# A DLRM tower on one core: 32-column sample products, 128-element Z copies, and an unrolled tile loop

## The chip, the cores and the metric

The kernel runs on one core of one Trainium2 chip. The metric is device time in microseconds: the median of the runs of one program. The core's engines are named as in the profile: PE (TensorE; PEld is its weight load), DVE (VectorE), ACT (ScalarE), POOL (GpSimd) and SP (SyncE, which here only issues DMAs).

## What is computed

The batch has 512 samples. Each has a dense vector of 128 numbers and 26 ids, and each id picks one row of 128 numbers from a table of its own. The kernel forms all inner products among these 27 vectors, puts the dense vector in front and behind, and runs a three-layer perceptron:

```
e  = stack([tbl_f[ids[:, f]] for f in range(26)], axis=1)     # [512, 26, 128]
sd = einsum('bfd,bd->bf', e, dense)                            # dense with each
ss = einsum('bfd,bgd->bfg', e, e); pairs = ss[:, iu, ju]       # upper triangle, 325
h  = concatenate([dense, sd, pairs, dense], axis=1)            # 607 columns
h  = maximum(h @ W_top1 + b_top1, 0)                           # 512
h  = maximum(h @ W_top2 + b_top2, 0)                           # 256
y  = h @ W_top3                                                # 1
```

## The kernel before

The batch is cut into four tiles of 128 samples. All arithmetic is in fp32, except the selection in the set-up, which uses fp32r.

**Set-up.** Of the 26 tables, seven of the smallest (1,000 rows) are not gathered: they are loaded whole (`table`, `load_table`, L256), and for each (u = 0 to 6, called a pick) a one-hot matrix of the ids is made by DVE (L395) and ACT (L464, L468), and PE multiplies table by one-hot (L613, L617, a high and a low part of the table). This gives the vectors of all 512 samples, already transposed, in `mlp`. ACT keeps them in `picked` (`keep_picked`, L473), and copies one tile's 128 columns into `vecsT` (`place_picked`, L438). The other 19 tables are gathered by POOL, one indirect DMA for a table and tile (L301), in six groups of four, four, four, four, three and one vectors (`GROUPS`; group 0 holds the dense vector as its first). PE transposes them (L523), and DVE (even groups) and ACT (odd groups) copy them from PSUM into `vecsT` (L323 to L331). `SETUP_GROUPS` says behind which pick a group of tile 0 is transposed; its last gathered vector, group 5, comes with group 4 behind pick 5.

**The tile loop** (L416, L496, L636: `Fori` over pairs of tiles, the two of a pair written out as s = 0, 1, so all the tiles' buffers are doubled and not fourfold). For a tile:

1. `products` (L532). `vecsT` holds 32 columns for a sample: its 27 vectors, three of them again, and two zeros. PE takes four samples at a time: weights are all 128 columns, the moving operand their 4 x 27 columns. Of the 128 x 108 result only the four diagonal blocks (32 x 27 each) are wanted. Each fp32 matmul stands in the trace as two passes, each a weight load and a matmul. The tile's 32 such matmuls come as four chunks (`NCH`) of 32 samples, each chunk in one of three pairs of PSUM banks.
2. The Z copies (`fill`, L338 to L355). For a chunk, DVE takes the blocks of the samples 0 and 1 of each four, ACT those of 2 and 3. For each block there are four copies of four columns for all 32 rows and four for the upper rows (`QUADS`), so 16 copies a chunk and engine, each of 32 elements a partition, 64 a tile. They lay the products out as `Z`, four slices of 128 x 128.
3. `layer1` (L554): 16 matmuls of Wz with Z (L562) once all Z copies are done. The dense part (`dense_layer1`, L526) runs before, in two halves. Then relu to `h1`, `layer2` (L568), relu to `h2`, `layer3` (L579), and a copy to `y` (L413).
4. In between stand the next tile's transposes: groups 0, 1 and 2 right behind `products` (L640), 3, 4 and 5 between the halves of layer 2 (L649 to L655), and `layer3` of a tile only within the next tile (L644). Their PSUM banks are those of chunks that have been copied.

## Time and profile before

| what | value |
|---|---|
| median of 3 runs | 148.07 us (147.6 to 149.17) |
| span of the profiled execution | 146.0 us |
| set-up, to the first sample product | 0 to 44.0 us |
| tile 0, to tile 1's first sample product | 25.75 us |
| tile 1 | 23.42 us |
| tile 2 | 25.09 us |
| tile 3 with the output | 27.7 us |

The profile gives one execution its span, from its first to its last instruction. The time of that execution outside the span isn't listed apart: the median of the runs is 2.07 us above the span. A share of busy time is over the whole span. The chain is the work that ended last, followed back from the end.

### The profile page before, as it was taken

To read this page: it belongs to the slowest core of one execution; us is meant where nothing else is said; L and a number is where in the kernel's file an instruction comes from. 1 tells how busy PE (TensorE), PEld (TensorE's weight loads), DVE (VectorE), ACT (ScalarE), POOL (GpSimd) and SP (SyncE) were. 2 spreads that over 40 slices of the span, in tenths; PEclk is the share of its full clock that TensorE was granted. 3 is DMA by queue.
4 is the path that set the end of the run, shared out by engine and by line. 5 is a ranking of instruction groups with operands and counts; after the bars stand their busy time and mean duration, and the time that the engine had idled before them with its cause. 6 is when DMAs were issued, how large, how long until landed. Compare 5 with 4: busy or idle time off the path is not lost.

```text
span 146.0 us, 2624 instructions
## 1 busy us (share of the span) xinstructions
PE 114.6 (79%) x700; PEld 98.5 (68%) x700; DVE 98.2 (67%) x370; ACT 101.1 (69%) x366; POOL 82.3 (56%) x84
## 2 busy tenths in 40 slices
PE   2639999999799944599994489996589999506994
PEld 1327677887579934499994269995459999403992
DVE  6159987999903999922399993289996129999011
ACT  5087799986954999923499996189997319998011
POOL 4787888888877777777777777777720000000000
PEclk9999999999999995559999779999555999985579
DMA  1566657544336521111221111111110000000000
GB/s 43 162 165 157 152 171 226 175 157 144 102 102 170 156 69 54 56 54 54 77 57 46 48 54 54 54 54 54 54 36 0 0 0 0 0 0 0 0 0 1
DMA packets 5601, 10.79 MB, mean 74 GB/s; under 512 B 2008, under 2 KB 3040, under 8 KB 5544
## 3 DMA queue, kind: packets, MB, share of 16 engines
q0 software_dynamic: 2432, 4.99, 14.4%
q1 hardware_dynamic: 3160, 5.70, 11.1%
q8 instruction: 3, 0.05, 0.1%
q14 instruction: 6, 0.05, 0.1%
HBM read 10.68 MB, written 0.00 MB: 73 GB/s over the span
## 4 chain that ended last, share of the span: by engine, by line
DVE 33%; PE 31%; POOL 16%; issue 11%; DMA 6%; ACT 1%; DVEq 0%; ACTq 0%
DVE Z L344 33%; POOL vecs L301 16%; PE mlp L562 15%; PE gram L546 6%; DMA vecs<-in_tbl_dram,ids_all 5%; PE gram L574 5%; PE gram L523 2%; PE mlp L613 1%; PE mlp L617 1%; DMA ids_all<-in_ids_dram 1%; PE mlp L529 1%; PE gram L582 0%; ACT vecsT L493 0%; ACT h L432 0%; DVE y L413 0%
## 5 line engine op out<-in xcount | busy, mean ns | idle before, releaser
L344 DVE COPY Z<-gram 32x32 f32<-32x32 f32 (+3 forms) x256 | 52.9, 207 | 18.5 <-PE gram L546 14.3
L344 ACT COPY Z<-gram 32x32 f32<-32x32 f32 (+3 forms) x256 | 53.5, 209 | 11.7 <-PE gram L546 8.2
L301 POOL DMA_INDIRECT vecs<-in_tbl_dram,ids_all x38 | 45.5, 1197 | 12.6 <-issue 11.0
L301 POOL DMA_INDIRECT vecs<-in_tbl_dram,idx x38 | 35.9, 945 | 11.6 <-issue 11.3
L546 PE MATMUL gram<-vecsT 128*128 128x108 f32 x256 | 30.3, 277 | 1.5 <-DVE Z L344 0.7
L546 PEld LDWEIGHTS gram<-vecsT 128*128 128x128 f32 x256 | 29.2, 192 | 2.7 <-issue 1.5
L562 PE MATMUL mlp<-Z,Wz 128*128 128x128 f32 x128 | 22.0, 351 | 3.8 <-DVE Z L344 3.8
L562 PEld LDWEIGHTS mlp<-Z,Wz 128*128 128x128 f32 x128 | 21.3, 264 | 4.9 <-DVE Z L344 4.9
L523 PE MATMUL gram<-ident,vecs 128*128 128x128 f32 x80 | 14.6, 313 | 12.2 <-DVE Z L344 11.2
L395 DVE TENSOR_SCALAR onehot<-wanted,row_no 125x512 fp32r<-125x512 f32 x45 | 18.7, 483 | 4.9 <-ACT wanted L451 4.5
L523 PEld LDWEIGHTS gram<-ident,vecs 128*128 128x128 f32 x80 | 10.7, 159 | 14.2 <-DVE Z L344 6.6
L613 PE MATMUL mlp<-onehot,tab_hi 125*128 125x512 f32 x56 | 16.7, 441 | 3.1 <-DVE onehot L395 3.1
L325 DVE COPY vecsT<-gram 128x256 f32<-128x256 f32 (+1 forms) x28 | 10.0, 428 | 9.0 <-PE gram L523 9.0
L613 PEld LDWEIGHTS mlp<-onehot,tab_hi 125*128 125x128 f32 x56 | 11.0, 204 | 7.2 <-issue 4.2
L617 PE MATMUL mlp<-onehot,tab_lo 125*128 125x512 f32 x56 | 14.3, 398 | 0.0
L455 ACT CAST tab_hi<-table 125x1024 fp32r<-125x1024 f32 x7 | 7.3, 1046 | 8.3 <-DMA table<-in_tbl_dram 8.3
L432 ACT ACTIVATE h<-mlp,cols 128x128 f32<-128x128 f32 x8 | 2.5, 364 | 14.5 <-PE mlp L562 14.5
L617 PEld LDWEIGHTS mlp<-onehot,tab_lo 125*128 125x128 f32 x56 | 10.8, 194 | 2.6 <-DVE tab_lo L398 0.4
L325 ACT COPY vecsT<-gram 128x128 f32<-128x128 f32 (+2 forms) x20 | 7.9, 482 | 4.0 <-PE gram L523 3.9
L398 DVE TENSOR_TENSOR tab_lo<-table,tab_hi 125x1024 fp32r<-125x1024 f32 x7 | 8.5, 1214 | 0.0
L574 PE MATMUL gram<-h,W2s 128*128 128x128 f32 x64 | 8.4, 276 | 0.0
L438 ACT COPY vecsT<-picked 128x128 f32 (+1 forms) x27 | 8.1, 452 | 0.2
(40 smaller groups left out, 72.5 us busy)
## 6 DMA issues: line engine op xcount, KB each, us to landing
table<-in_tbl_dram SPq DMA_DIRECT2D x7, 500.0 KB
vecs<-in_tbl_dram,ids_all POOLq DMA_INDIRECT x38, 4.8
vecs<-in_tbl_dram,idx POOLq DMA_INDIRECT x38, 2.4
W2s<-in_W_top_dram SPq DMA_DIRECT2D x1, 512.0 KB, 8.9
Wz<-in_W_top_dram SPq DMA_DIRECT2D x25, 16.0 KB
vecs<-in_r_dense_features_dram SPq DMA_DIRECT2D x4, 64.0 KB
Wda<-in_W_top_dram SPq DMA_DIRECT2D x1, 256.0 KB, 5.7
Wdb<-in_W_top_dram SPq DMA_DIRECT2D x1, 256.0 KB, 16.1
```

What stands on the lines that cost most here:

```text
L301: nc.gpsimd.indirect_dma_start(vecs[:, s, v, :], None, tables[v - 1], bass.IndirectOffsetOnAxis(ids_of_tile[:, v - 1:v], 0)).then_inc(gath ...
L325: last = copy(vecsT[:, s, :, v0:v0 + nv], tp_bank[g][:, n * P:(n + nv) * P].rearrange("d (v b) -> d b v", v=nv))
L344: return copy(dst, src)
L395: nc.vector.tensor_scalar(onehot[:, u % 2, r, :], wanted[:, u, :], row_no[0:KP, r:r + 1], None, ALU.is_equal).then_inc(onehot_dve, 1)
L398: nc.vector.tensor_tensor(tab_lo[:, u % 2], table[:, u], tab_hi[:, u % 3].bitcast(F32), ALU.subtract).then_inc(lo_ready, 1)
L438: nc.scalar.copy(vecsT[:, s, :, picks[u]], picked[:, u, bass.ds(first, P)])
L523: last = nc.tensor.transpose(tp_bank[g][:, n * P:(n + 1) * P], vecs[:, s, v, :], ident[:])
L546: last = nc.tensor.matmul(gram[:, BUFFER[ch], m // BG, o:o + GS * NV], vecsT[:, s, b:b + GS, :].rearrange("d b v -> d (b v)"), vecsT[:, s, ...
L562: last = nc.tensor.matmul(mlp[:, n // 2, (n % 2) * P:(n % 2 + 1) * P], Wz[:, g, n * P:(n + 1) * P], Z[:, g, :], start=False, stop=(g == ZC ...
L574: last = nc.tensor.matmul(l2_acc[e], W2s[:, n, e * P:(e + 1) * P], h1[:, n, :], start=(n == 0), stop=(n == N1T - 1))
L613: nc.tensor.matmul(mlp[:, (NPK - u) % 2, :], tab_hi[:, u % 3, r, :], onehot[:, u % 2, r, :], start=(r == 0), stop=False)
L617: last = nc.tensor.matmul(mlp[:, (NPK - u) % 2, :], tab_lo[:, u % 2, r, :], onehot[:, u % 2, r, :], start=False, stop=(r == R - 1))
```

## The change

- **Sample products.** One matmul now takes one sample: 32 weight columns and 27 moving columns, with its 32 x 27 result in partitions 32i to 32i + 31 of PSUM for the sample i of each four, which is a quarter of the array's columns. A tile has 128 such matmuls in place of 32, all of one piece, in two PSUM banks. The kernel signals `gram_full` once a tile.
- **Z copies.** 16 a tile and engine, each of 128 elements a partition, in place of 64 of 32.
- **Picks** are copied from `mlp` straight into `vecsT` for all four tiles (`place`), one copy of 128 x 512 in place of `keep_picked` and the `place_picked` of each tile. `vecsT` and `denseT` are fourfold.
- **Room.** `vecs` has three slots and holds the gathered vectors alone. `table` and `wanted` have four slots in place of seven, so tables 4, 5 and 6 wait until DVE has used 0, 1 and 2 (`lo_ready`). The dense vectors of all tiles are one load. SP issues Wda and Wdb ahead of table 5, and table 6 behind eight parts of Wz.
- **Order.** Group 5 of tile 0 is transposed behind pick 6. In a tile: products, dense part, layer 1, layer 2, layer 3, and then all six groups of the next tile, in two banks `tp`, one for each copying engine. The tile loops are written out, and POOL's gathers take all their ids from `ids_all`.

```diff
-        wanted = sb("wanted", [KP, NPK, B])
-        table = sb("table", [KP, NPK, R, D])
+        TB = 4
+        wanted = sb("wanted", [KP, TB, B])
+        table = sb("table", [KP, TB, R, D])
...
-        picked = sb("picked", [P, NPK, B])
-        gram = psum("gram", [P, 3, 2, 512])
+        gram = psum("gram", [P, 4, 512])
+        tp = psum("tp", [P, 2, 512])
         mlp = psum("mlp", [P, 2, 512])
-        BUFFER = [0, 1, 2, 0]
...
-        SETUP_GROUPS = [[], [], [0, 1], [2], [3], [4, 5], []]
...
+        SETUP_GROUPS = [[], [], [0, 1], [2], [3], [4], [5]]
...
             def load_table(u):
-                sp.dma_start(table[:, u], tables[picks[u] - 1].rearrange("(p r) d -> p r d", r=R)
+                if u >= TB:
+                    sp.wait_ge(lo_ready, u - TB + 1)
+                sp.dma_start(table[:, u % TB], tables[picks[u] - 1].rearrange("(p r) d -> p r d", r=R)
                              ).then_inc(table_loaded[u], 16)
...
             load_table(1)
-            load_dense(0, 0)
+            sp.dma_start(dense_sb[:], dense_t).then_inc(dense_loaded, 16)
             sp.dma_start(rows[0:N1T, :], b1.rearrange("(n p) -> n p", p=P)).then_inc(rows_loaded, 16)
             sp.dma_start(rows[N1T:N1T + N2T, :], b2.rearrange("(n p) -> n p", p=P)).then_inc(rows_loaded, 16)
             sp.dma_start(rows[N1T + N2T:NR, :], W3.rearrange("(n p) o -> n (p o)", p=P)).then_inc(rows_loaded, 16)
-            for u in range(2, NPK):
-                load_table(u)
-            load_dense(1, 1)
+            load_table(2)
+            load_table(3)
+            load_table(4)
             sp.dma_start(Wda[:], W1[0:D, :]).then_inc(wd_loaded, 16)
             sp.dma_start(Wdb[:], W1[W1.shape[0] - D:W1.shape[0], :]).then_inc(wd_loaded, 16)
+            load_table(5)
             sp.wait_ge(wz_zeroed, 1)
-            for dst, src in wz_parts():
-                sp.dma_start(dst, src).then_inc(wz_loaded, 16)
+            load_wz(0, 8)
+            load_table(6)
+            load_wz(8, len(parts))
             sp.dma_start(W2s[:], W2.rearrange("(k p) n -> p k n", p=P)).then_inc(w2_loaded, 16)
...
+                    if t >= SLOTS:
+                        pool.wait_ge(tp_full[g % 2], GPE * (t - SLOTS) + g // 2 + 1)
                     for v in vs:
...
-            def products(i, s):
-                for ch in range(NCH):
-                    eng.wait_ge(gram_full, NCH * (2 * i + s) + ch + 1)
-                    def fill(j, k, rows, c0):
-                        src = gram[QUAD * j:QUAD * j + rows, BUFFER[ch], :, 0:BG * GS * NV].rearrange(
-                            "r a (q j c) -> r j a q c", q=BG, j=GS)[:, j, :, :, c0:c0 + ZC]
-                        dst = Z[QUAD * k:QUAD * k + rows, :, CH * ch:CH * (ch + 1)].rearrange(
-                            "r c (a q j) -> r j a q c", q=BG, j=GS)[:, j]
-                        return copy(dst, src)
...
+            def products(t):
+                eng.wait_ge(gram_full, t + 1)
+                def fill(j, k, n_rows, c0):
+                    src = gram[QUAD * j:QUAD * j + n_rows, 0:GB, 0:MB * GC].rearrange(
+                        "r a (q i c) -> r i a q c", q=MB, i=SM)[:, j % SM, :, :, c0:c0 + ZC]
+                    dst = Z[QUAD * k:QUAD * k + n_rows, :, :].rearrange(
+                        "r c (a q j) -> r j a q c", q=MB, j=GS)[:, j]
+                    return copy(dst, src)
...
-            def keep_picked(u):
+            def place(u):
                 act.wait_ge(selected, u + 1)
-                nc.scalar.copy(picked[:, u, :], mlp[:, (NPK - u) % 2, :]).then_inc(picked_ready, 1)
+                nc.scalar.copy(vecsT[:, :, :, picks[u]],
+                               mlp[:, u % 2, :].rearrange("d (t b) -> d t b", b=P)).then_inc(placed, 1)
...
-            with act.Fori(0, NT // 2) as i:
-                for s in range(2):
-                    products(i, s)
-                    with if_next(act, i, s):
-                        transposes(*after(i, s), [1])
-                        for u in range(NPK):
-                            place_picked(*after(i, s), u)
-                    layer1(i, s)
-                    with if_next(act, i, s):
-                        transposes(*after(i, s), [3, 5])
-                    layer2(i, s)
+            for t in range(NT):
+                products(t)
+                layer1(t)
+                layer2(t)
+                if t + 1 < NT:
+                    transposes(t + 1, range(NG))
...
-            def products(i, s):
-                t = 2 * i + s
+            def products(t):
                 for e in range(2):
                     pe.wait_ge(tp_copied[e], GPE * (t + 1))
-                for ch in range(NCH):
-                    if ch in (1, 2):
-                        with if_prev(pe, i, s):
-                            pe.wait_ge(h2_ready[ch % 2], t)
-                    if ch == 3:
-                        for e in range(2):
-                            pe.wait_ge(gram_copied[e], NCH * t + 1)
-                    for m in range(CH // GS):
-                        b = CH * ch + GS * m
-                        o = (m % BG) * GS * NV
+                    if t:
+                        pe.wait_ge(gram_copied[e], t)
+                for m in range(NM):
+                    for i in range(GS // SM):
+                        b, o = GS * m + SM * i, (m % MB) * GC
                         last = nc.tensor.matmul(
-                            gram[:, BUFFER[ch], m // BG, o:o + GS * NV],
-                            vecsT[:, s, b:b + GS, :].rearrange("d b v -> d (b v)"),
-                            vecsT[:, s, b:b + GS, 0:NV], start=True, stop=True)
-                        if ch == 0 and m == 0:
-                            last.then_inc(tile_transposed, 1)
-                    last.then_inc(gram_full, 1)
-            def layer1(i, s):
-                t = 2 * i + s
+                            gram[CT * i:CT * (i + 1), m // MB, o:o + GC],
+                            vecsT[:, t, b:b + SM, :].rearrange("d b v -> d (b v)"),
+                            vecsT[:, t, b:b + SM, 0:NV], start=True, stop=True)
+                last.then_inc(gram_full, 1)
...
+            def layer1(t):
+                if t:
+                    pe.wait_ge(y_copied, t)
+                    pe.wait_ge(h2_ready[1], t)
+                for n in range(N1T):
+                    nc.tensor.matmul(mlp[:, n // 2, (n % 2) * P:(n % 2 + 1) * P], Wd[:, n * P:(n + 1) * P],
+                                     denseT[:, t, :], start=(n % 2 == 0), stop=False, skip_group_check=True)
                 for e in range(2):
-                    pe.wait_ge(gram_copied[e], NCH * (t + 1))
-                pe.wait_ge(wz_loaded, 16 * len(wz_parts()))
+                    pe.wait_ge(gram_copied[e], t + 1)
                 for n in range(N1T):
...
+            def layer2(t):
                 for e in range(N2T):
-                    for n in (2 * half, 2 * half + 1):
+                    for n in range(N1T):
+                        if e == 0 and n % 2 == 0:
+                            pe.wait_ge(h1_ready[n // 2], t + 1)
                         last = nc.tensor.matmul(l2_acc[e], W2s[:, n, e * P:(e + 1) * P], h1[:, n, :],
                                                 start=(n == 0), stop=(n == N1T - 1))
-                    if half:
-                        last.then_inc(l2_full[e], 1)
+                    last.then_inc(l2_full[e], 1)
...
-            dense_layer1(0, 0)
+            pe.wait_ge(placed, NPK)
             pe.wait_ge(pad_zeroed, 1)
-            pe.wait_ge(last_placed, 1)
-            with pe.Fori(0, NT // 2) as i:
-                for s in range(2):
-                    products(i, s)
-                    with if_next(pe, i, s):
-                        transposes(*after(i, s), [0, 1, 2])
-                    with if_prev(pe, i, s):
-                        for e in range(2):
-                            pe.wait_ge(gram_copied[e], NCH * (2 * i + s) + 3)
-                        layer3(2 * i + s - 1)
-                    dense_layer1(s, 1)
-                    layer1(i, s)
-                    with if_next(pe, i, s):
-                        pe.wait_ge(h1_ready[0], 2 * i + s + 1)
-                        transposes(*after(i, s), [3])
-                    layer2(i, s, 0)
-                    with if_next(pe, i, s):
-                        transposes(*after(i, s), [4])
-                    layer2(i, s, 1)
-                    with if_next(pe, i, s):
-                        transposes(*after(i, s), [5])
-                        dense_layer1(1 - s, 0)
-            layer3(NT - 1)
+            pe.wait_ge(wanted_ready, NPK)
+            for t in range(NT):
+                products(t)
+                if t == 0:
+                    pe.wait_ge(wz_loaded, 16 * len(wz_parts()))
+                    pe.wait_ge(w2_loaded, 16)
+                layer1(t)
+                layer2(t)
+                layer3(t)
+                if t + 1 < NT:
+                    transposes(t + 1, range(NG))
```

How the instructions stand. On PE, in a tile with a next one, from the wait for the Z copies on (before; `gram<-ident,vecs` are transposes, `h,W2s` is layer 2, `h,cols` layer 3, `denseT,Wd` the dense part):

```order
L562 MATMUL mlp<-Z,Wz 128x128 x16
L523 MATMUL gram<-ident,vecs 128x128 x4
L574 MATMUL gram<-h,W2s 128x128 x4
L523 MATMUL gram<-ident,vecs 128x128 x3
L574 MATMUL gram<-h,W2s 128x128 x4
L523 MATMUL gram<-ident,vecs 128x128
L529 MATMUL mlp<-denseT,Wd 128x128 x2
```

The same place and the next tile's products in the changed kernel:

```order
L487 MATMUL mlp<-denseT,Wd 128x128 x4
L493 MATMUL mlp<-Z,Wz 128x128 x16
L504 MATMUL mlp<-h,W2s 128x128 x8
L511 MATMUL mlp<-h,cols 1x128 x2
L465 MATMUL tp<-ident,dense_sb 128x128
L465 MATMUL tp<-ident,vecs 128x128 x19
L476 MATMUL gram<-vecsT 32x27 x128
```

The twenty transposes have moved from behind the products and from within layer 2 to behind layer 3, and layer 3 from the next tile into its own.

DVE's Z copies, one chunk of four in the kernel before (ISA and REGISTER_ALU rows reckon the value of a wait from the loop's register):

```order
L344 COPY Z<-gram 32x8x4 x8
L352 ISA
L344 COPY Z<-gram 10x8x4
L344 COPY Z<-gram 15x8x4
L344 COPY Z<-gram 19x8x4
L344 COPY Z<-gram 10x8x4
L352 REGISTER_ALU
L344 COPY Z<-gram 10x8x4
L344 COPY Z<-gram 15x8x4
L344 COPY Z<-gram 19x8x4
L344 COPY Z<-gram 10x8x4
```

The whole of a tile in the changed kernel, with what DVE does until the next tile's:

```order
L310 COPY Z<-gram 32x32x4 x8
L310 COPY Z<-gram 10x32x4
L310 COPY Z<-gram 15x32x4
L310 COPY Z<-gram 19x32x4
L310 COPY Z<-gram 10x32x4 x2
L310 COPY Z<-gram 15x32x4
L310 COPY Z<-gram 19x32x4
L310 COPY Z<-gram 10x32x4
L338 TENSOR_SCALAR h<-mlp,cols 128x128 x3
L379 COPY y<-mlp 1x128
L290 COPY denseT<-tp 128x128
L292 COPY vecsT<-tp 128x128x2 x2
```

One such list of 16 copies stands for a tile now, where four stood, and the copies out of the transposes come behind the copy to `y`.

## Rows read from the trace of the kernel before

**Rows 1.** The page: busy time, granted clock in 40 slices, chain by line.

```profile
PE 114.6 (79%) x700; PEld 98.5 (68%) x700; DVE 98.2 (67%) x370; ACT 101.1 (69%) x366; POOL 82.3 (56%) x84
...
PEclk9999999999999995559999779999555999985579
...
DVE Z L344 33%; POOL vecs L301 16%; PE mlp L562 15%; PE gram L546 6%; DMA vecs<-in_tbl_dram,ids_all 5%; PE gram L574 5%; PE gram L523 2%; PE mlp L613 1%; PE mlp L617 1%; DMA ids_all<-in_ids_dram 1%; PE mlp L529 1%; PE gram L582 0%; ACT vecsT L493 0%; ACT h L432 0%; DVE y L413 0%
```

**Rows 2.** The chain in order of time: start us, us, what.

```profile
39.05 0.33 PE gram L523
...
44.01 2.02 PE gram L546 x16
...
60.40 6.14 PE mlp L562 x32
...
69.76 2.02 PE gram L546 x16
...
86.14 3.83 PE mlp L562 x32
...
93.18 2.02 PE gram L546 x16
...
109.57 5.48 PE mlp L562 x32
...
118.27 2.02 PE gram L546 x16
...
134.66 6.54 PE mlp L562 x32
```

**Rows 3.** Timeline of VectorE over the second tile.

```profile
71.80 14.27 DVE L344 COPY Z<-gram 32x32 f32<-32x32 f32 x64 [2.69 <-PE gram L546]
86.11 0.29 DVE L323 COPY denseT<-gram 128x128 f32<-128x128 f32 x1
...
87.32 0.95 DVE L325 COPY vecsT<-gram 128x128 f32<-128x128 f32 x3
...
91.66 0.63 DVE L325 COPY vecsT<-gram 128x128 f32<-128x128 f32 x2 [2.77 <-PE gram L523]
```

**Rows 4.** Weight loads, ns min/median/max, of 128 columns (L546) and one (L582).

```profile
L546 PEld LDWEIGHTS gram<-vecsT x256: 186/192/192, 44.0 to 125.7; 128*128 128x128 f32 x128
...
L582 PEld LDWEIGHTS gram<-h,cols x16: 79/82/128, 83.6 to 143.6; 128*1 128x1 f32 x16
```

**Rows 5.** Timeline of the weight loads near the end.

```profile
143.13 0.09 PEld L582 LDWEIGHTS gram<-h,cols 128*1 128x1 f32 x2 [0.19 <-DVE h L372]
```

**Rows 6.** Windows within L562: stretch, us, PE, PEld, DVE, ACT, POOL busy, clock, DMA.

```profile
60.40:65.50 5.10, 5.10 (x25) 5.10 (x26) 2.69 (x9) 2.56 (x9) 3.88 (x5) 0.52 0.19 57
86.14:90.00 3.86, 3.86 (x34) 3.86 (x35) 2.75 (x10) 2.62 (x9) 2.94 (x4) 1.00 0.18 51
```

**Rows 7.** Lines by form: one Z copy and one placed pick.

```profile
L344 DVE COPY Z<-gram 32x32 f32<-32x32 f32 x128 | 26.5, 207 | 16.5 <-PE gram L546 14.3
...
L438 ACT COPY vecsT<-picked 128x128 f32 x21 | 5.5, 457 | 0.0
```

**Rows 8.** The chain at the program's end.

```profile
141.19 1.95 PE gram L574 x16
...
143.17 0.38 ACT h L432
...
144.01 0.37 DVE y L413
```

**Rows 9.** ScalarE's timeline in the set-up, around the last table.

```profile
36.39 1.05 ACT L455 CAST tab_hi<-table 125x1024 fp32r<-125x1024 f32 x1 [1.11 <-DMA table<-in_tbl_dram]
...
38.94 0.73 ACT L464 ACTIVATE onehot<-wanted,row_neg 125x512 fp32r<-125x512 f32 x1
```

**Rows 10.** GpSimd's last gather, and the time to landing of vecs.

```profile
106.05 0.94 POOL L301 DMA_INDIRECT vecs<-in_tbl_dram,idx  x1 [0.30 <-issue]
...
DMA to landing us min/median/max: 2.4/2.5/7.4
```

More of the change, by code:

```diff
@@ L45, in dlrm_tower_kernel @@
     QUADS = [(10, 1, 23), (15, 11, 0), (19, 15, 6), (10, 7, 19)]
[L46 to L49 removed]
+    CT = 32
+    SM = CT // QUAD
+    GS = P // QUAD
+    NM = P // GS
+    GB = 2 * SM
+    MB = NM // GB
+    GC = SM * NV
+    assert MB * GC <= 512 and SM * QUAD == CT
     NPK = 7
@@ L416, in _ @@
[L416 to L427 removed]
+            transposes(0, SETUP_GROUPS[NPK - 1])
@@ L508, in _, with transposes @@
+                    transposes(0, SETUP_GROUPS[u - 1])
+            place(NPK - 1)
+            transposes(0, SETUP_GROUPS[NPK - 1])
+            act.wait_ge(cols_ready, 1)
+            for t in range(NT):
+                products(t)
[3 more added lines that the diff above has]
+                    transposes(t + 1, range(NG))
         @block.tensor
         def _(pe):
-            def transposes(i, s, groups):
-                t = 2 * i + s
+            def transposes(t, groups):
@@ L512, in transposes @@
                 for g in groups:
-                    e = g % 2
-                    if g < 4 and not isinstance(i, int):
-                        for half in range(2):
-                            pe.wait_ge(gram_copied[half], NCH * (t - 1) + (3 if g >= 2 else 2))
+                    e, seen = g % 2, GPE * t + g // 2
+                    if seen:
+                        pe.wait_ge(tp_copied[e], seen)
                     if g == 0:
-                        pe.wait_ge(dense_loaded[s], 16 * (i + 1))
```

217 lines of the change are left out of this document (84 added, 133 removed).

## The prediction, made before the changed kernel ran

> **What bounds the kernel now.** I read the page first [rows 1]. No engine is full: PE is busy 79% of the span, ACT 69%, DVE 67%. The chain by line gives DVE's Z copies 33% and layer 1 on PE 15%, so the end is set by stages that follow one another. The granted clock stands at 9 or more in most slices and drops to 5 once in most tiles. Second, the chain in order of time [rows 2]. The set-up takes 44.01 us. Then the first products of the tiles start at 44.01, 69.76, 93.18 and 118.27, which is 24.75 us a tile for the first three, and 27.7 for the last with the output. A tile has four steps on the chain: 2.02 us of products (the first chunk), the Z copies, layer 1 (6.14, 3.83, 5.48 and 6.54 us, mean 5.50), and layer 2 with transposes in its gaps, until the next products. For tile 1 that last step is 93.18 - 89.97 = 3.2 us. Third, the timeline of DVE [rows 3]: its 64 Z copies of a tile run in one row of 14.27 us, 0.223 us each. The first waits for the first chunk, and PE's other three chunks (6 us), the next tile's transposes and layer 3 all lie beside these copies. Whoever cuts the copies brings that cover to light.
>
> **The change, part by part.**
>
> *Products.* 128 matmuls of two passes replace 32 of two: 256 passes a tile, not 64. What is a pass of 32 columns worth? In the chain 16 passes of 128 columns take 2.02 us with the last one's tail, and 32 of layer 1 take 3.83 at full clock, 0.12 each [rows 2]. The load, not the matmul, is likely to set the pace of a sample product, since 27 columns are moved and 32 loaded. A load of 128 columns lasts 192 ns and one of a single column 82 [rows 4]: 110 ns for 127 columns, so 0.87 ns a column over a latency that overlaps. For 32 columns this gives 28 ns; with some 3 ns between passes I take 31. Then the products take 256 x 0.031 = 7.9 us, and with 0.3 us until the first copy 8.2 us in place of 2.04 (71.80 - 69.76) ahead of the first copy: **+6.2 us a tile**. The ends: if four column quarters work side by side, a matmul costs its own two passes' 31 ns and little more, 17 ns a pass, 4.4 us a tile. Two one-column loads together take 0.09 us, where one takes 0.082 [rows 5], so issuing a queued load costs at most 0.01 us and does not forbid that. At half clock the pass doubles: layer 1 ran 25 passes in 5.10 us at 0.52 of the clock, 0.204 us, and 34 in 3.86 at 1.00, 0.114 us [rows 6], a factor of 1.8. That would be 56 ns, or 14.3 us a tile. A pass at the full price of 0.112 us would be 28.7 us; the loads by width [rows 4] speak clearly against it.
>
> *Z copies.* 16 of 128 elements a partition in place of 64 of 32. A copy of 32 elements lasts 0.207 us [rows 7] and they follow at 0.223. The nearest copy of 128 elements, 128x128, lasts 0.29, and three that write `vecsT` take 0.95 together, 0.32 each at most [rows 3]. I take 0.30, so 4.8 us for 14.3: **-9.5 us a tile**. The ends are 16 x 0.223 = 3.6 us, if the pace is one of issue, and 16 x 0.35 = 5.6. ACT does as many in the same time (the chain names DVE, which was never far behind ACT).
>
> *What loses its cover.* PE now waits for the copies with only the dense part to do, and after layer 1 everything is in a row. Layer 2: ACT's two relus of layer 1 end some 0.7 us behind it (one lasts 0.38 [rows 8], the second overlaps the first), and 12 of its 16 passes come after that: 16 take 1.95 with their tail [rows 8], so 12 some 1.4, together 2.1. ACT's relu of layer 2, 0.38, follows, 0.4 with the hand-over, and then layer 3 starts [rows 8]. The transposes: layer 3's last two passes and group 0's four let DVE start after 0.85 us; it needs 1.21 to copy group 0 out (86.11 to 87.32 [rows 3]) and a tail of 0.1; then group 2's transposes with their latency 0.65 and copies 0.95 [rows 3], group 4's 0.55 and 0.63 [rows 3], and 0.1 to the products: 5.1 us. The two `tp` banks make this a ladder: PE may not refill DVE's bank until DVE has emptied it. ACT's ladder is no longer, as its picks (21 copies of 0.457 us, one more form apart, [rows 7]) are gone from the tiles, where they lay beside layer 1 and cost nothing. So from layer 1's end to the next products 2.1 + 0.4 + 5.1 = 7.6 us, in place of 3.2: **+4.4 us** for each of three tiles. In the last tile only layer 2's wait is new: **+0.3 us**.
>
> *Layer 1* itself is unchanged. In both kernels PE waits before it for the copies, so I keep its mean of 5.50 us, which lies between its times at the two clocks.
>
> *Set-up.* Before, group 5 waited for the last gather of tile 0 until 39.05, with pick 6 behind it [rows 2]. Now pick 6 may go first, which would save up to 3.9 us if the rest kept pace. But its table is later. It landed at 36.39, and ACT had waited 1.11 us for it [rows 9]. It now stands behind 192 KB more of dense vectors and behind Wda and Wdb (512 KB, of which a good part moved earlier than this table before, too). I take 1.0 us later. Then ACT's high part ends at 38.45. Until its one-hot starts ACT copies a pick and group 3, which takes 1.6 us (about as much stood between 37.44 and 38.94 before [rows 9]), and the one-hot's two steps of 0.7 each end at 41.45. PE's last high and eight low passes take 2.15, the last placing and group 5's copy 1.15. Products start at 44.8: **+0.8 us** (43.8 if the table isn't late, 46.8 if it is 3 us late). The waits for a free `table` slot ask for DVE work of 13 to 24 us, long done when the queue comes to it. W2 is still issued last by SP, at about 45 us, and lands near 55, beside tile 0's products and copies.
>
> *Gathers.* Nothing holds them back, as before: the last was issued at 106.05, took 0.94 and landed 2.5 us later [rows 10], at 109.5. Tile 3's transposes come at about 119 in my sum, so gathers hide as long as a tile takes more than some 21 us. Writing the loops out takes away register and branch work that lay beside waits: nothing.
>
> **The sum.** A tile that has a next one: +6.2 - 9.5 + 4.4 = +1.1 us; three give +3.3. The last: +6.2 - 9.5 + 0.3 = -3.0. Set-up +0.8. The span goes from 146.0 to 147.1. The runs' median lies 2.07 above the span, so **149.2 us**, which is 0.7% above 148.07. About 1% is what a measurement of this kernel can tell from no change.
>
> **Rivals.**
>
> *B. The quarters work side by side.* Each matmul goes to another quarter than the one before, so its load may run beside the other's passes: 17 ns a pass. Each tile saves 256 x 14 ns = 3.6 us, four 14.3, and the time is 134.9. For it speaks the cheap issue [rows 5]; against it, that in layer 1 and the products one load follows another at the loads' own pace, and no row has two at once. The Trainium skill (TensorEngine Tiling (Array Packing), Key Properties) says that different tiles of the array can load and multiply in parallel. By that rule the time is this rival's. The Trainium skill (the same page, Instruction Overhead) also holds a rule against the change: a matmul carries about 60 cycles, one moved column costs as much as sixty, and no tiling factor should come from a dimension that is small already. By that, an estimate from the page, a pass can't fall below 25 ns and this rival would end near 143. No row here has a matmul of so few columns.
>
> *C. The products meet the half clock.* This is the case on the other side. The place is the 256 passes behind the ladder of transposes, where PE has gaps between groups; the clock fell after such waits in most tiles [rows 1, 6]. In the kernel before, all loads of the products lasted 186 to 192 ns [rows 4], so all ran at full clock, with PE busy in a row before them; now 7.6 us with gaps precede them. At 56 ns for all passes a tile gets 6.4 us longer: 174.8 in all; with half of them cold 162. It decides early: my sum is already 0.7% above the old time, and one or two passes in a hundred at half clock carry it over 1%.
>
> *D. Each pass has a floor of its own.* No row shows a pass shorter than 0.11 us, so a floor anywhere between 31 and 110 ns is open. At twice my price, 62 ns, a tile gets 7.9 us longer, 180.9. The Trainium skill (TensorE: Matmul & The Clock Gate, Back-to-back issue gap) gives about 62 ns for a matmul when the sequencer's firmware decodes it. No run shows which way this chip decodes; two loads within 0.01 us [rows 5] came from a full queue and prove little.
>
> *E. The copies don't shrink as taken*, 0.223 or 0.35 us each: 4.9 us less or 3.2 us more in all. This is part of my own range.
>
> **How the numbers follow.** My forecast 0.42, with a range of its own of 144 to 154 (copies and set-up to either side). B 0.25, C 0.18, D 0.10. 0.05 is left for a mixture. Faster by over 1% (below 146.6): B, 0.12 of the forecast's own range and 0.03 of the rest, 0.40. Slower by over 1% (above 149.55): C, D, 0.14 of the forecast's and 0.02, 0.44. Within: 0.16. The range goes to B at the low end and past the half-cold case at the high end, 135 to 170; a full C, and D, are left out.
>
> **What would show it.** Right: products of a tile in 8 us, 31 ns from pass to pass; 16 Z copies in 4.8 us; 7.6 us from layer 1's end to the next products; tile to tile near 26 us; first products near 45 us; PE idle under 4 us before layer 1. B would show 4 to 5 us for the products and tiles of 22; then POOL's last gathers come close to the chain. C shows the clock at half within the products; D full clock and yet 50 ns or more a pass. The step most in doubt is the price of a pass: each nanosecond is worth 1.02 us of the time.

## The result, and the profile after

The changed kernel takes 152.27 us (median of 4 runs, 150.87 to 153.36); the kernel before, run beside it on the same chip, takes 148.62. The ratio is 1.0211 with a 95% interval of 1.0122 to 1.0299; it is taken over the fast runs alone, so it is not the quotient of the two medians. The change makes the kernel slower, by something between 1 and 3%. The forecast was 149.2 us. The profiled execution took 150.87 us and its span is 148.8, so 2.07 us lie around the span, as before. Its fellow runs have spans of 150.1, 150.5 and 151.4; the one that is read here is the shortest.

The page of the changed kernel answers to [rows 1] with these lines (busy time, granted clock in 40 slices, the queue that brings instructions, the chain by engine):

```profile
PE 98.2 (66%) x1468; PEld 79.9 (54%) x1468; DVE 70.5 (47%) x178; ACT 69.1 (46%) x148; POOL 81.7 (55%) x84
...
PEclk9999999999999955599975558999985799995599
...
q8 instruction: 11, 0.18, 0.5%
...
PE 35%; DVE 19%; DMA 16%; ACT 15%; issue 9%; SPq 4%; ACTq 0%; DVEq 0%
```

The change took 28 us of work off DVE and 32 off ACT, and 16 off PE. Little of it reached the end, since every engine now waits more. Note "issue 9%": about 13 us in which the chain's engine waited for nothing that the profile shows. Five waits within the products, named below, are 8.5 us of it.

The chain in order of time, over the second tile (start us, us, what), answers to [rows 2]:

```profile
72.98 1.38 PE gram L476 x75
74.37 1.91 issue
76.28 2.07 PE gram L476 x117
78.35 1.93 issue
80.28 0.45 PE gram L476 x9
80.75 0.38 ACT Z L310
...
87.17 5.29 PE mlp L493 x32
92.49 0.64 ACT h L386 x2
93.17 1.62 PE mlp L504 x12
94.81 0.38 ACT h L386
95.23 0.38 PE mlp L511 x2
95.61 0.60 PE tp L465 x4
...
100.67 1.22 PE gram L476 x72
```

Read it as four steps: products from 72.98 to 80.75 with two holes of 1.9 us; 16 copies until 87.17; layer 1; then layers 2 and 3 and the transposes one after the other until the next products at 100.67, 8.2 us after layer 1's end. The tiles begin at 47.48, 72.98, 100.67 and 126.85. The four layers 1 take 5.64, 5.29, 6.32 and 5.58 us, mean 5.71.

PE's timeline shows the holes by their length in passes, here for all four tiles:

```profile
47.48 3.00 PE L476 MATMUL gram<-vecsT 128*32 128x27 f32 x199 [1.29 <-ACT vecsT L292]
51.73 0.69 PE L476 MATMUL gram<-vecsT 128*32 128x27 f32 x57 [1.25 <-issue]
...
72.98 1.38 PE L476 MATMUL gram<-vecsT 128*32 128x27 f32 x114 [0.68 <-DVE vecsT L292]
76.28 2.07 PE L476 MATMUL gram<-vecsT 128*32 128x27 f32 x128 [1.91 <-issue]
80.28 0.43 PE L476 MATMUL gram<-vecsT 128*32 128x27 f32 x14 [1.93 <-issue]
...
100.67 2.21 PE L476 MATMUL gram<-vecsT 128*32 128x27 f32 x157 [0.69 <-DVE vecsT L292]
104.35 1.21 PE L476 MATMUL gram<-vecsT 128*32 128x27 f32 x99 [1.47 <-issue]
...
126.85 1.88 PE L476 MATMUL gram<-vecsT 128*32 128x27 f32 x200 [0.69 <-DVE vecsT L292]
130.64 0.68 PE L476 MATMUL gram<-vecsT 128*32 128x27 f32 x56 [1.91 <-issue]
```

The middle stretch of tile 1 is 128 passes, a load and a matmul each: 256 instructions. The page counts 11 packets of instructions in 0.18 MB, some 16 KB each, where the kernel before had 3 in 0.05 MB. The Trainium skill (Runtime: NRT & Kernel Launch, Instruction fetch mechanics) has an engine refilled in blocks of 16 KiB, 256 instructions, and calls the cost of crossing from one to the next mostly hidden. The size agrees with the trace; the cost doesn't: PE stood for 1.9 us at both holes of this tile and for 1.25, 1.47 and 1.91 us in the others.

The holes come behind the passes 199, 114 and 242, 157 and 200 of the four tiles, while the products change their PSUM bank at pass 128 in every tile. So neither the bank nor the quarter marks the place.

PE's clock falls within the products of tile 1. The next rows are stretches of it: start and end, length, the busy time of PE, PEld, DVE, ACT and POOL with the instructions in brackets (one that is under way at an edge counts on both sides), then the granted clock, the DMA share and GB/s:

```profile
72.98:74.37 1.39, 1.38 (x114) 1.18 (x115) 0.00 (x0) 0.00 (x0) 0.98 (x2) 1.00 0.24 59
76.28:76.60 0.32, 0.32 (x39) 0.32 (x39) 0.00 (x0) 0.00 (x0) 0.25 (x1) 1.00 0.05 13
76.60:78.35 1.75, 1.75 (x112) 1.62 (x100) 0.00 (x0) 0.00 (x0) 1.21 (x2) 0.50 0.17 47
80.28:80.70 0.42, 0.42 (x15) 0.36 (x14) 0.00 (x0) 0.00 (x0) 0.12 (x1) 0.50 0.00 0
```

PE stood for 1.9 us, worked for 0.3 us at full clock (1.00, 2.4 GHz) and then had half of it (0.50, 1.2 GHz) until the end of the products. The products of the other three tiles ran at 1.00, those behind the equally long hole of tile 3 too.

DVE's timeline of its Z copies, and one copy by form, answer to [rows 3, 7]:

```profile
52.69 6.26 DVE L310 COPY Z<-gram 32x128 f32<-32x128 f32 x16 [9.55 <-PE gram L476]
```

```profile
L310 DVE COPY Z<-gram 32x128 f32<-32x128 f32 x32 | 12.1, 378 | 28.0 <-PE gram L476 27.5
...
L427 ACT COPY vecsT<-mlp 128x512 f32<-128x512 f32 x7 | 7.6, 1084 | 1.4 <-PE mlp L545 1.4
```

Sixteen copies take 6.26 us, 0.39 each. The second row is the placing of a pick from PSUM: 1.08 us in the set-up, where a copy of 0.59 us stood and then one of 0.457 in each tile [rows 7].

The weight loads and products by line answer to [rows 4]:

```profile
L476 PEld LDWEIGHTS gram<-vecsT x1024: 106/109/159, 47.4 to 131.1; 128*32 128x32 f32 x171
L476 PE MATMUL gram<-vecsT x1024: 185/192/255, 47.5 to 131.1; 128*32 128x27 f32 x171
```

One load lasts 109 ns and one matmul 192 from start to end. Neither is the pace: 114 passes fit in 1.38 us, 12 ns each, so several are under way at once. In tile 3, behind the last gather, 200 passes fit in 1.88 us, 9 ns each.

ACT's timeline in the set-up answers to [rows 9]:

```profile
39.67 1.05 ACT L409 CAST tab_hi<-table 125x1024 fp32r<-125x1024 f32 x1 [1.80 <-DMA table<-in_tbl_dram]
...
46.10 1.01 ACT L427 COPY vecsT<-mlp 128x512 f32<-128x512 f32 x1 [1.45 <-PE mlp L545]
```

The last table lands at 39.67, 3.3 us later than before. The last gather is issued at 105.55 and answers to [rows 10]: hidden, as tile 3's transposes come at 121.78.

### The profile page after: what moved, and what is told of

The parts are those of the page before. It is cut to its first block, busy times and chain, and to the rows that moved or that the text cites. A ratio compares the mean times of both kernels' runs of the same rounds, so it can differ in the third digit from the quotient of the medians.

```text
span 148.8 us, 3517 instructions
## 1 busy us (share of the span) xinstructions
PE 98.2 (66%) x1468; PEld 79.9 (54%) x1468; DVE 70.5 (47%) x178; ACT 69.1 (46%) x148; POOL 81.7 (55%) x84
## 4 chain that ended last, share of the span: by engine, by line
PE 35%; DVE 19%; DMA 16%; ACT 15%; issue 9%; SPq 4%; ACTq 0%; DVEq 0%
DMA table<-in_tbl_dram 16%; PE mlp L493 15%; PE gram L476 9%; ACT Z L310 8%; DVE Z L310 8%; DVE vecsT L292 5%; PE mlp L504 4%; PE tp L465 4%; DVE onehot L360 4%; SPq L234 3%; ACT h L386 3%; DVE tab_lo L363 2%; ACT vecsT L427 1%; PE mlp L545 1%; PE mlp L511 1%
## 5 line engine op out<-in xcount | busy, mean ns | idle before, releaser
L276 POOL DMA_INDIRECT vecs<-in_tbl_dram,ids_all x76 | 80.8, 1063 | 24.2 <-issue 22.6
L310 DVE COPY Z<-gram 32x128 f32<-32x128 f32 (+2 forms) x64 | 24.1, 377 | 28.5 <-PE gram L476 27.5
L310 ACT COPY Z<-gram 32x128 f32<-32x128 f32 (+2 forms) x64 | 24.3, 379 | 24.5 <-PE gram L476 23.7
L476 PE MATMUL gram<-vecsT 128*32 128x27 f32 x1024 | 13.2, 199 | 12.2 <-issue 8.5
L476 PEld LDWEIGHTS gram<-vecsT 128*32 128x32 f32 x1024 | 11.5, 113 | 14.3 <-issue 11.5
L465 PE MATMUL tp<-ident,vecs 128*128 128x128 f32 x76 | 11.0, 278 | 4.7 <-DVE vecsT L296 3.1
L465 PEld LDWEIGHTS tp<-ident,vecs 128*128 128x128 f32 x76 | 8.6, 141 | 6.8 <-DVE vecsT L296 3.8
L292 ACT COPY vecsT<-tp 128x128 f32<-128x128 f32 (+2 forms) x20 | 8.0, 477 | 9.2 <-PE tp L465 9.2
L292 DVE COPY vecsT<-tp 128x256 f32<-128x256 f32 (+1 forms) x28 | 10.0, 423 | 4.2 <-PE tp L465 4.2
L504 PE MATMUL mlp<-h,W2s 128*128 128x128 f32 x64 | 8.9, 281 | 1.1 <-ACT h L386 1.1
```

What stands on the lines that cost most here:

```text
L276: nc.gpsimd.indirect_dma_start(vecs[:, t % SLOTS, AT[v], :], None, tables[v - 1], bass.IndirectOffsetOnAxis(ids_all[:, t, v - 1:v], 0)).th ...
L292: last = copy(vecsT[:, t, :, v0:v0 + nv], bank[:, n * P:(n + nv) * P].rearrange("d (v b) -> d b v", v=nv))
L310: return copy(dst, src)
L465: last = nc.tensor.transpose(tp[:, e, n * P:(n + 1) * P], src, ident[:])
L476: last = nc.tensor.matmul(gram[CT * i:CT * (i + 1), m // MB, o:o + GC], vecsT[:, t, b:b + SM, :].rearrange("d b v -> d (b v)"), vecsT[:, t ...
L504: last = nc.tensor.matmul(l2_acc[e], W2s[:, n, e * P:(e + 1) * P], h1[:, n, :], start=(n == 0), stop=(n == N1T - 1))
```

## The experiments

Each is the changed kernel with one edit, unless it says otherwise. The kernel before ran beside all of them, and ratios are to it.

**Is it the code that PE waits for?** The same 256 passes a tile as four rounds of a hardware loop over 32 matmuls, so that a quarter of the code serves. This leaves out the products of samples 32 to 127, whose Z is not computed; the number and shape of the instructions run is kept, apart from one matmul more.

```
-                for m in range(NM):
+                with pe.Fori(0, 4):
+                    for m in range(NM // 4):
```

> Changed kernel with the products of a tile in a hardware loop: four rounds over the same 32 matmuls, so the code of a round is 128 instructions and is in place after the first round. It leaves out the products of the samples 32 to 127 of each tile (those of the first 32 are made four times); the number of passes is the same, 256 and two more. CODE theory: a pass takes about 9 ns, and the gaps of about 2 us inside the products are PE waiting for the next 16,384 bytes of its code (256 instructions, 128 passes). Then the gaps of 2 us go, the products take 2.5 to 3.6 us up to the first Z copy in every tile (5.2, 7.8, 5.2, 4.5 before), and the time falls by 8 to 11 us against the changed kernel, to some 142 to 144. ARRAY theory (rival): the gaps come from the array or from the PSUM writes of so many small matmuls. Then one or two gaps of 2 us stay in each tile and the time stays within 1% of 152.3.

145.69 us (144.76 to 146.99), ratio 0.978 [0.969, 0.987]. Products to first copy take 4.36, 4.40, 4.25 and 3.65 us. No 2 us hole is left in PE's timeline of tile 1:

```profile
71.81 0.82 PE L477 MATMUL gram<-vecsT 128*32 128x27 f32 x64 [0.77 <-DVE vecsT L292]
72.87 2.97 PE L477 MATMUL gram<-vecsT 128*32 128x27 f32 x192 [0.25 <-issue]
```

The waits for code are shown, at 6.6 us in the medians (152.27 - 145.69) and 6.1 by the four stages. A part of that is the clock, which now stays at 1.00 in the products of tile 1: 142 passes took 2.5 us behind the first hole, and at the 12 to 14 ns of passes at full clock they would take 1.7 to 2.0, so 0.5 to 0.8 us, an estimate. The saving is below what was expected, because gaps of 0.1 to 0.4 us stay. They lie between the stretches of 64 passes, which are the rounds of the loop; inside a round 64 passes take 0.75 us in tile 3, 12 ns each, and with the gaps it is 16 ns (4.40 us less the tail of 0.3, over 256). What makes PE pause at a round's end is open.

**Half as many instructions, each twice as wide.** Two halves of 64 columns in place of four quarters, 64 matmuls a tile.

```
-    CT = 32
+    CT = 64
```

> Changed kernel with CT = 64: two samples a matmul, half of the array's columns, 64 matmuls and 128 passes a tile (256 instructions), four PSUM banks; the Z copies keep 128 elements. CODE theory: half the code, so one piece of 16,384 bytes a tile instead of two. Two halves side by side, each pass about twice as long as a load of 64 columns allows (56 ns on a half, so 28 ns a pass): 3.6 us, long enough to hide most of a fetch. Products 3.8 to 5.0 us in every tile against a mean of 5.7, time 2 to 8 us less than the changed kernel. ARRAY theory (rival): the gaps come with the number of small matmuls or are unchanged, products 5 us and more, time within 1.5% of 152.3.

143.56 us (142.55 to 145.44), ratio 0.962 [0.954, 0.970]. All four tiles take the same:

```profile
72.18 3.96 PE gram L476 x128
```

No hole; 31 ns for a pass of 64 columns. The code theory holds again: 256 instructions a tile, in 3.96 us, come in time. The granted clock is 1.00 in these stretches, and in those of the next run.

**Do the quarters work side by side?** The same 128 matmuls with the quarter in the outer loop, so that 32 matmuls in a row use one quarter.

```
-                for m in range(NM):
-                    for i in range(GS // SM):
+                for i in range(GS // SM):
+                    for m in range(NM):
```

> Changed kernel with the same 128 products of a tile in another order: 32 samples one after the other on one quarter of the array's columns, then the next quarter. SIDE-BY-SIDE theory: a pass is cheap (9 ns) because the matmuls before and after it are on other quarters and work beside it; on one quarter a load of 32 columns must end before the next, about 30 ns a pass. Then the products take 7 to 8.5 us in every tile, the gaps for code shrink to nothing (256 instructions now last 4 us), and the time rises by 6 to 11 us against the changed kernel, to 158 to 163. NARROW theory (rival): a narrow pass is cheap wherever it lies. Then passes stay at 9 to 12 ns, the products at 4.5 to 7.8 us with their gaps, and the time within 1% of 152.3.

159.96 us (159.55 to 160.26), ratio 1.079 [1.072, 1.085].

```profile
75.05 7.97 PE gram L476 x256
```

31 ns a pass in every tile, and no hole though the code is as long: a block of 128 passes now lasts 4 us. So neighbours in different quarters overlap, neighbours in one do not. The Trainium skill (TensorEngine Tiling (Array Packing), Key Properties) says that different tiles load and multiply in parallel; the traces agree, with 12 ns a pass against 31. What in a quarter makes a pass wait, the load or the result's way out, isn't separated. The two kernels also bound the supply: the changed kernel's tile 1 needs 4.0 us from one hole's end to the next (76.28 to 80.28), as long as e5 takes over a block without a hole; in e7_covered below it is 3.5 us (72.09 to 75.55). So a block of 256 instructions takes 3.5 to 4 us to come when PE has used up what it had.

**Why are the copies long? First the order of the walk.**

```
-                    return copy(dst, src)
+                    return copy(dst.rearrange("r a q c -> r c a q"), src.rearrange("r a q c -> r c a q"))
```

> Changed kernel with the elements of each Z copy walked in another order: a copy now takes, for each of its four columns, all 32 samples in turn, instead of four columns for each sample. Data and results are the same. WALK theory: a Z copy takes 0.389 us instead of the 0.30 that I predicted because each element goes to an address 512 bytes from the one before. With the new order a copy takes 0.27 to 0.32 us, the 16 of a tile 4.4 to 5.1 us instead of 6.3, and the time falls by 5 to 7 us. FIXED theory (rival): 32 partitions and 128 elements cost 0.38 in any order, and the time stays within 1%.

151.1 us (148.88 to 151.88), ratio 1.020 [1.012, 1.028]; 16 copies still take 6.24 us. In both walks no two words written in turn are neighbours: 512 bytes apart in the one, 16 in the other.

**Then neighbouring words.** Z's samples in another order, so that each copy writes rows of 32 neighbouring words; the dense part and the copy to `y` follow it.

```
-                        "r c (a q j) -> r j a q c", q=MB, j=GS)[:, j]
-                    return copy(dst, src)
+                        "r c (j a q) -> r j c a q", q=MB, j=GS)[:, j]
+                    return copy(dst, src.rearrange("r a q c -> r c a q"))
```

> Changed kernel with Z's 128 samples in the order sample mod 4, then sample div 4, so each Z copy writes rows of 32 neighbouring words instead of words 16 bytes apart; the dense part's moving operand and the copy to y follow that order, results are the same. Only the walk was changed in e2 (no gain), so the spacing of the written words is what is left on the write side. WRITE theory: words written apart cost about 1.75 ns each, neighbouring ones 1.1, as in the 128x128 copies out of the transposes (373 ns into vecsT, 128 bytes apart; 291 ns into denseT, in a row). A Z copy then takes 0.28 to 0.31 us, 16 of them 4.7 to 5.2 us, and the time falls by 4 to 6 us. READ theory (rival): the reads from PSUM at a step of 27 words cost it, a copy stays at 0.37 to 0.39 us and the time within 1%.

143.08 us (140.84 to 147.67), ratio 0.963 [0.957, 0.969].

```profile
52.90 4.77 DVE L310 COPY Z<-gram 32x128 f32<-32x128 f32 x16 [9.50 <-PE gram L477]
```

4.77 us for 6.26, so 6 us in all. The median fell by 9.2. In its profiled execution (140.84 us, its fastest) 2.9 us come from tile 1's products, which took 4.9 us for 7.8, and 1.2 from layer 1, now 5.41 us in the mean. Tile 1 had one hole for two, and its clock stayed at 1.00:

```profile
71.13 3.35 PE L477 MATMUL gram<-vecsT 128*32 128x27 f32 x242 [0.68 <-DVE vecsT L292]
75.61 0.32 PE L477 MATMUL gram<-vecsT 128*32 128x27 f32 x14 [1.14 <-issue]
```

It was so in e2_copy_order and e3_tables too, while e7_covered had both holes and the half clock behind the first. These four kernels have the changed kernel's products, and their waits come behind the same passes of each tile. Why the wait at pass 114 comes in some executions and not in others is open. With the old copies e3_tables has the same 4.9 us, so the 2.9 us can't be put down to the copies.

The write pattern is the price: the reads are those of e2_copy_order, only the writes differ. Before, a copy of 32 elements took 207 ns [rows 7] and now one of 128 takes 378: 1.78 ns an element for the 96 more. The Trainium skill (Vector Engine (DVE) Microarchitecture Reference, Measured stream behaviour on trn2) has, for a program with two sources, 1.71 ns a column where the destination hops by 4 KiB at every element, 2.50 where it steps by 24 words, and 1.05 for runs of at least two words. By the first, an estimate, the copy is 207 + 96 x 1.71 = 371 ns, and the trace comes near it, at 378. By the second it would be 447 ns, which no copy here took, with steps of 128 words or of 4.

**The set-up.** The seven tables first in SP's queue, as before the change; Wz in one piece behind them.

```
             load_table(4)
+            load_table(5)
+            load_table(6)
...
-            load_table(5)
...
-            load_table(6)
```

> Changed kernel with SP's old order of loads: tables 4, 5 and 6 one behind the other, Wda and Wdb behind them and all Wz parts behind those. ORDER theory: the first product starts at 47.5 us and not at 44 to 45 because table 6, issued behind Wda, Wdb and eight Wz parts, arrives at 39.7 us. Then it arrives at 36 to 37.5, the first product starts 2 to 3.5 us earlier, at 44 to 45.5, and the time falls by 2 to 3.5 us (Wz and W2 come later, up to 2 us of it may be given back in tile 0). COPY theory (rival): the longer placing copies (1.08 us each from PSUM into all four tiles, 0.58 + 0.43 before) and the larger dense load make it late; then table 6 comes at 39 or later and the time stays within 1%.

150.2 us (148.23 to 151.04), ratio 1.013 [1.007, 1.019]. The products start at 45.84 for 47.48:

```profile
38.04 1.05 ACT L408 CAST tab_hi<-table 125x1024 fp32r<-125x1024 f32 x1 [1.19 <-DMA table<-in_tbl_dram]
```

Table 6 is 1.6 us earlier, and so are the products; tile 0's products then waited 2.4 us for code, for 1.5, so part was given back. It is smaller than expected, and the interval overlaps that of the changed kernel, so the median shows no gain that is clear of noise. The start is still 1.8 us behind the 44.01 of the kernel before; what holds it was not tested.

**The transposes back in the gaps.** Each engine's groups again ahead of layer 1, layer 2 and layer 3 (DVE's shown; ACT's and PE's likewise).

```
                 products(t)
+                transposes(t + 1, [0] if more else [])
                 layer1(t)
+                transposes(t + 1, [2] if more else [])
                 layer2(t)
+                transposes(t + 1, [4] if more else [])
...
-                if t + 1 < NT:
-                    transposes(t + 1, range(NG))
```

> Changed kernel with the transposes back under cover: groups 0 and 1 of the next tile behind the products, 2 and 3 behind layer 1, 4 and 5 behind layer 2 and ahead of layer 3, with the copies out in the same order on DVE and ACT. COVER theory: the 8.2 us from layer 1's end to the next products are a ladder of transposes and copies that nothing hides; they become 4 to 5 us, each of three tiles 3 to 4 us shorter, tile 3's first product at 114 to 117 us and the time 141 to 144. It can't gain more than until POOL's last gather lands at 109.5. WAIT theory (rival): DVE and ACT are the bound and only shift the same copies, or PE now waits for gathers: under 1.5 us a tile, time 148 or more.

137.97 us (136.79 to 139.14), ratio 0.931 [0.924, 0.939]. PE's timeline, from tile 0's layer 1 to tile 1's products:

```profile
63.76 0.72 PE L497 MATMUL mlp<-Z,Wz 128*128 128x128 f32 x5
64.32 1.04 PE L469 MATMUL tp<-ident,vecs 128*128 128x128 f32 x8
65.19 1.95 PE L508 MATMUL mlp<-h,W2s 128*128 128x128 f32 x16
66.98 0.60 PE L469 MATMUL tp<-ident,vecs 128*128 128x128 f32 x4
67.51 0.60 PE L515 MATMUL mlp<-h,cols 128*1 128x128 f32 x4
68.25 1.58 PE L480 MATMUL gram<-vecsT 128*32 128x27 f32 x114 [0.15 <-DVE vecsT L292]
```

3.8 us (64.48 to 68.25) for 8.2 between the two, and as much in the other two tiles: 13.2 of the 14.3 us that were saved.

**Put together.** The last edit and `CT = 64`:

> The covered transposes of e7 together with CT = 64 of e4 (half the passes and half the code). COVER theory: a tile takes 20 to 21 us instead of 24.5, tiles 1, 2 and 3 would start at 68, 88 and 109 us; tile 3 then waits for the last gathers (landing near 109.5) and starts its products at 110 to 112; the end comes 21.3 us later, span 131 to 134 and time 133.5 to 136. WAIT theory (rival): the two gains don't add (e4's 143.6 keeps at 141 or more) because DVE and ACT, or the gathers of the tiles 1 and 2, bound it.

133.55 us (132.4 to 134.85), ratio 0.895 [0.888, 0.902]. Then with the Z order of e6_contig and the tables of e3_tables as well:

> Four edits at once: transposes back in the gaps, quarters of 64 columns, the four tables first in SP's queue, Z copies that write 32 neighbouring words. If the gains ADD, this run is e8_covered_ct64 (133.55 us) less 1.5 us for each of four tiles (copies 4.77 instead of 6.3 us) and less 1.6 us of set-up: 125.5 to 127.5 us, with tile to tile about 19.1 us. Rival GATHERS: the last gathers do not move with the rest. In e8 the last one is issued near 104 us; tile 3's last transposes then come near 100 us, so PE would wait some 4 to 8 us for group 5 of tile 3, and the time would be 130 to 133 us.

133.83 us (130.18 to 134.59): the median shows no gain by them, though one of the four runs came to 130.18. The profiled execution is the slowest of the four (134.59 us), and its chain says what held it. POOL has 60% of it, where it had none in the changed kernel and none in e8_covered_ct64, and PE's timeline ahead of tile 3's products shows who is late:

```profile
104.53 0.63 PE L469 MATMUL tp<-ident,vecs 128*128 128x128 f32 x4 [2.50 <-DMA vecs<-in_tbl_dram,ids_all]
104.99 2.79 PE L508 MATMUL mlp<-h,W2s 128*128 128x128 f32 x16
108.20 0.87 PE L469 MATMUL tp<-ident,vecs 128*128 128x128 f32 x3 [0.42 <-DMA vecs<-in_tbl_dram,ids_all]
109.44 0.45 PE L469 MATMUL tp<-ident,vecs 128*128 128x128 f32 x1 [0.37 <-DMA vecs<-in_tbl_dram,ids_all]
```

The last gather is issued at 106.85 and lands 2.46 us later. Behind the wait of 2.50 us layer 2 had a granted clock of 0.66 and took 2.79 us, where it takes 1.95 in e8_covered_ct64. Two early gathers had taken 3.2 us each (12.74 and 16.25), and my next theory was that the tables ahead of them were to blame. So the same kernel with the tables where the change puts them, and e8_covered_ct64 once more beside it:

> As e9_all, but with the tables where the changed kernel loads them, between the parts of Wz. In e9_all two early gathers took 3.2 us each and the last one was issued at 106.85 us; in e8_covered_ct64, with this load order, at 103.05. If TABLES-DELAY-GATHERS is right, the last gather is issued at 103 to 104 us again, it lands near 106, tile 3's products start at 106.5 to 108 instead of 110.76, and the time is 129.5 to 131.5 us, faster than both. Rival CHAIN: the gathers do not bind, tiles follow at some 19.5 us from 47.5, tile 3 starts near 105.5 to 106 and nothing waits for the gathers: 127 to 128.5 us. Rival NOISE (the two slow gathers have nothing to do with the order): last gather near 106.9 again and 132 to 134.5 us.

> The kernel of e8_covered_ct64 once more, on the same chip as e10_contig_ct64, so that the two are compared side by side: 133 to 134 us; last gather issued near 103 to 104 us.

132.13 us (129.46 to 134.51) and 132.84 (132.65 to 135.1). The medians differ by less than the runs do. But two of e10_contig_ct64's four runs, 129.46 and 130.85 us, lie 1.8 to 3.2 us below the lowest of e8_again; no profile shows these two, and whether their gathers came earlier is open. In the profiled execution (133.41 us) that theory fell: the last gather of e10_contig_ct64 came at 106.96 all the same, after early gathers of 2.0, 2.35 and 3.61 us at other places,

```profile
35.65 3.61 POOL vecs L276
106.96 2.44 DMA vecs<-in_tbl_dram,ids_all
110.50 3.96 PE gram L481 x128
```

while e8_again issued it at 103.11. What decides the length of an early gather is open. What is shown is that in the profiled executions of e9_all and e10_contig_ct64 the gathers are the bound: 76 of them, most of 0.94 us with 0.31 us between them.

## Why the prediction came near by errors that cancel

The median was 3.1 us above the forecast and within its range. The sum for the profiled execution was off by 1.7 us (span 148.8 for 147.1), but of its terms two held and four did not.

*Products (+6.2 us a tile): the step that failed.* The sum took 31 ns a pass for passes one after another, and was right for those: 31 in e5_quarter_runs. But the change puts neighbours in different quarters, and they overlap. The load's length by its columns was the wrong row to read, since it says nothing of the next quarter. Rival B had the mechanism. Its pace of 17 ns was still high where the code is at hand (9 to 14 ns at full clock); e1_loop comes to 16 only with the gaps between its rounds. The products took 5.2, 7.8, 5.2 and 4.5 us for 8.2 forecast: 10 us less than the sum had. B's own 4.4 us a tile missed since it had PE's supply of instructions at no cost. "Writing the loops out: nothing" was the step under it: the loops that the change removed had kept the code at three packets.

The estimate by the Trainium skill (TensorEngine Tiling (Array Packing), Instruction Overhead), no pass under 25 ns, doesn't hold for the array as a whole (two passes, one matmul, in 24 ns in tile 1's first stretch and in 19 in tile 3's); inside one quarter the 31 ns lie above it and don't test it. Rival D fell with it: 62 ns a pass is seen nowhere. Rival C fell as a whole, since no tile's products took 14 us, but its mechanism came in part: some 100 of tile 1's 256 passes had half the clock, behind a wait for code and not behind the ladder where C looked for it, and that cost the 0.5 to 0.8 us above.

*Z copies (-9.5 us a tile): mis-sized.* 6.3 us for 4.8, beyond the bound of 5.6. I took the price from two kinds of copies [rows 3]. The one into `denseT` writes neighbouring words (0.29 us); these hop. The three into `vecsT` hop too, by 128 bytes, and I divided their 0.95 us by three. But one of them lasts 384 ns in the kernel before, so they overlap in the trace:

```profile
L325 DVE COPY vecsT<-gram 128x128 f32<-128x128 f32 x12 | 4.6, 384 | 9.0 <-PE gram L523 9.0
```

The Z copies last as long (378 ns) and don't overlap, 16 in 6.26 us. Why the ones do and the others don't is open. With neighbours (e6_contig) the term is 4.77, as the forecast had it. The row with the same pattern was there, 207 ns for 32 elements [rows 7], and I let it set only the low end. Cost 6 us.

*The uncovered ladder (+4.4 us): the mechanism right, the size 0.6 short.* 8.2 us from layer 1's end to the next products, for 7.6. e7_covered shows the term by itself: back under cover the stage takes 3.8 us, so the cover is worth 4.4 us in each of three tiles. It is one of the change's two large losses; the other is the products, 3.6 us in each of four (5.7 for 2.04 in the mean).

*Set-up (+0.8 us): mis-sized.* First products at 47.48 for 44.8. Table 6 was 3.3 us late, not 1.0; the case of 3 us late was worked out at 46.8 and kept as a bound. Of the 2.7 us, e3_tables gives 1.6 back.

*Layer 1 (no change): held*, 5.71 us for 5.50, 0.8 us in all. *Gathers hidden: held*; in e9_all and e10_contig_ct64 they are not.

Together: 147.1 - 10.1 (products) + 6.3 (copies and the hand-over to layer 1) + 1.8 (ladder) + 2.7 (set-up) + 0.8 (layer 1) = 148.6, against a span of 148.8. The 1.4 us from there to the median are the other runs' longer spans; which step grew in them no profile shows.

## What to carry to other kernels

Price a narrow matmul by where its neighbour goes: side by side only if the two use different quarters, and then count the instructions too, because unrolled short instructions can use up their code faster than it comes (3.5 to 4 us a block of 256 here). Price a copy from a row with the same step between written words, not the same number of elements. Before cutting a long stage, list what lies beside it; here the shorter copies and the moved transposes laid bare 4.4 us a tile, and moving the transposes back made a kernel slower by 2% into one faster by 7%, by 10.5% with halves in place of quarters.

## What the runs showed of the hardware

Column quarters of the array overlap in fp32: 9 to 14 ns a pass at full clock (200 passes in 1.88 us, 242 in 3.35), where one quarter alone takes 31; two halves of 64 columns take 31 for a pass twice as wide. PE can wait 1.1 to 2.4 us for code in the middle of straight-line code (1.05 and 2.37 in e7_covered), and did so only where a block lasts less than some 4 us: not with 31 ns a pass (e5_quarter_runs), not with half the instructions (e4_ct64), not in a loop (e1_loop). Behind such a wait of 1.9 or 2.3 us the granted clock fell to 0.50 within the products of tile 1 (changed kernel, e7_covered); where that wait stayed away it was 1.00 throughout these products (e6_contig). Behind a wait of 1.91 us in tile 3 the 56 passes left ran at 1.00. A copy of 32x128 takes 378 ns on DVE when it writes single words 16 or 512 bytes apart and 282 when it writes rows of 32 words; on ACT it is 380 and 258. Gathers in steady state are issued every 1.25 us. Where the last one landed at 109.3 and 109.4 us (e9_all, e10_contig_ct64) the spans were 132.6 and 131.4 us.
